# A mixture-of-experts stage rewritten: routing weights spread as bfloat16 pieces, weights loaded during attention, the next pass's front between gate/up products, loops written out

### Which function is being tuned?

```python
x = x + ga * _L1_attn_ref(h, ...)            # out @ Wo + bo at its end
h = _layernorm(x) * (1 + cb) + sb
# _L1_ffn_ref, H = 256, F = 176, E = 8, TOPK = 2
logits = x @ gate_w
probs = jax.nn.softmax(logits); topw, sel = jax.lax.top_k(probs, TOPK)
topw = topw / jnp.sum(topw, axis=-1, keepdims=True)
combine = jnp.sum(jax.nn.one_hot(sel, E) * topw[..., None], axis=1)
g = jnp.einsum('th,ehf->etf', x, w_gate)
u = jnp.einsum('th,ehf->etf', x, w_up)
a = jax.nn.silu(g) * u
y = jnp.einsum('etf,efh->eth', a, w_down)
out = jnp.einsum('eth,te->th', y, combine)
x = x + gb * out
```

### What does the change do?

The attention loop of every engine is written out. A new object `Ffn1Weights` lives through attention: its loads are issued in unit 1, and in unit 2 GpSimd multiplies the output projection and down weights by the gates, for each batch, and adds the gated output bias to x. `ffn1_phase` is written out for its four passes and takes tiles in pairs of one batch. The next pass's front stands inside the steps of the present one. Its normalisation and modulation run on ScalarE. The routing weights go as three bfloat16 pieces, stacked on 24 rows, against an expansion matrix in bfloat16. The down products of steps 0 to 8 of two tiles come ahead of the wait for the last two steps.

```diff
         def turns(eng, body):
-            for u in range(BUF):
-                body(u, u, True, u >= 1, u >= 2)
-            with eng.Fori(0, (UNITS - BUF) // BUF) as j:
-                for p in range(BUF):
-                    body(j * BUF + (BUF + p), p, True, True, True)
-            for u in range(UNITS - (UNITS - BUF) % BUF, UNITS + 2):
-                body(u, u % BUF, u < UNITS, u <= UNITS, True)
+            for u in range(UNITS + 2):
+                body(u, u % BUF, u < UNITS, 1 <= u <= UNITS, u >= 2)
...
+                if u == 1:
+                    sh.f1.load(sp, A)
...
+                if u == 2:
+                    sh.f1.fold(pool, sh)
...
+    def load(self, sp, A):
+        for dst, src in ((self.w_o[B - 1][:], A["a_wo"]), (self.b_o[B - 1][:], A["a_bo"].to_broadcast([P, DIM])), (self.w_r[:], A["f1_router"]),
+                         (self.iota[:], A["f1_iota"]), (self.w_d[B - 1][:], A["f1_wd"]), (self.w_g[:], A["f1_wg"]), (self.w_u[:], A["f1_wu"])):
+            sp.dma_start(dst, src).then_inc(self.loaded, 16)
+        for j in range(PARTS):
+            sp.dma_start(self.expand_f[j * E8:(j + 1) * E8, :], A["f1_expand"]).then_inc(self.loaded, 16)
+
+    def fold(self, pool, sh):
+        pool.wait_ge(self.loaded, 16 * self.LOADS)
+        pool.tensor_copy(self.expand[:], self.expand_f[:]).then_inc(self.folded, 1)
...
+        for b in range(B):
+            attn_gate, ffn_gate = sh.gate[:, 1, 0, b, :], sh.gate[:, 1, 1, b, :]
+            pool.tensor_tensor(self.w_o[b][:], self.w_o[B - 1][:], attn_gate.unsqueeze(1).to_broadcast([P, KT, DIM]), ALU.mult).then_inc(self.folded, 1)
...
+            for f in range(FT):
+                pool.tensor_tensor(self.w_d[b][:, f, :], self.w_d[B - 1][:, f, :], ffn_gate, ALU.mult).then_inc(self.folded, 1)
...
+            for c in range(CH):
+                pool.tensor_tensor(sh.x[:, c, b, :], sh.x[:, c, b, :], self.b_o[b][:], ALU.add).then_inc(self.folded, 1)
...
+            def spread(it, f):
+                if f >= 2:
+                    pe.wait_ge(ccp, it * FT + f - 1)
+                elif f == 0:
+                    pe.wait_ge(ct_sb, it + 1)
+                pe.matmul(bank[f % 2][:], wt.expand[:, f * P:(f + 1) * P], comb_t[:], start=True, stop=True).then_inc(mm_c, 1)
...
+            for it in range(ITS):
+                more = it + 1 < ITS
+                a, b = 2 * it + 2, 2 * it + 3
+                gate_up(it, 0)
+                gate_up(it, 1)
+                turn_weights(it)
+                spread(it, 0)
+                spread(it, 1)
+                for f in range(2, FT):
+                    spread(it, f)
+                    gate_up(it, f)
+                    if more:
+                        if f == 2:
+                            turn_attended(a)
+                        if f == 3:
+                            project_attended(a)
+                        if f == 5:
+                            turn_normed(a)
+                        if f == 6:
+                            route(a)
+                            turn_attended(b)
+                        if f == 7:
+                            project_attended(b)
+                        if f == 9:
+                            turn_normed(b)
+                if more:
+                    route(b)
+                pe.wait_ge(ccp, (it + 1) * FT)
+                pe.wait_ge(hd, it * FT + EARLY)
+                contract(it, 1, range(EARLY))
+                contract(it, 0, range(EARLY))
                 pe.wait_ge(hd, (it + 1) * FT)
+                contract(it, 1, range(EARLY, FT))
+                contract(it, 0, range(EARLY, FT))
+                if more:
+                    pe.wait_ge(lg, 2 * it + 4)
+                contract(it, 2, range(FT))
+                contract(it, 3, range(FT))
...
+            def add_attended(p):
+                q = p % 2
+                dve.wait_ge(mm_o, p + 1)
+                dve.tensor_tensor(both(p), front_banks(p)[1][:].rearrange("p (t d) -> p t d", t=2), both(p), ALU.add).then_inc(x3, 1)
...
+                for f in range(FT + 1):
+                    if f < FT:
+                        gate_part(it, f)
+                    if f > 0:
+                        hidden(it, f - 1)
+                    if more:
+                        if f == 4:
+                            add_attended(a)
+                        if f == 7:
+                            choose(a)
+                        if f == 8:
+                            add_attended(b)
+                        if f == 9:
+                            combine(a)
+                if more:
+                    choose(b)
+                    combine(b)
```

More of the change, by code:

```diff
@@ L1863, with __init__ @@
 FT = E8 * FF // P
+ITS = NT // 4
+EARLY = FT - 2
+class Ffn1Weights:
+    def __init__(self, sb, sem):
+        self.w_o = [sb(f"f1_wo{b}", [P, KT, DIM]) for b in range(B)]
+        self.b_o = [sb(f"f1_bo{b}", [P, DIM]) for b in range(B)]
+        self.w_r = sb("f1_router", [P, KT, E8])
+        self.w_g = sb("f1_wg", [P, KT, FT * P])
+        self.w_u = sb("f1_wu", [P, KT, FT * P])
+        self.w_d = [sb(f"f1_wd{b}", [P, FT, DIM]) for b in range(B)]
+        self.expand_f = sb("f1_expand_f", [PARTS * E8, FT * P])
+        self.expand = sb("f1_expand", [PARTS * E8, FT * P], BF16)
+        self.ident = sb("f1_ident", [P, P], BF16)
+        self.iota = sb("f1_iota", [P, E8])
+        self.loaded, self.folded = sem("f1_loaded"), sem("f1_folded")
+    LOADS = 7 + PARTS
+    def load(self, sp, A):
[7 more added lines that the diff above has]
+        pool.tensor_copy(self.expand[:], self.expand_f[:]).then_inc(self.folded, 1)
+        pool.tensor_copy(self.ident[:], sh.masks[:, 0:P]).then_inc(self.folded, 1)
+        for b in range(B):
+            attn_gate, ffn_gate = sh.gate[:, 1, 0, b, :], sh.gate[:, 1, 1, b, :]
+            pool.tensor_tensor(self.w_o[b][:], self.w_o[B - 1][:], attn_gate.unsqueeze(1).to_broadcast([P, KT, DIM]), ALU.mult).then_inc(self.folded, 1)
+            pool.tensor_tensor(self.b_o[b][:], self.b_o[B - 1][:], attn_gate, ALU.mult).then_inc(self.folded, 1)
+            for f in range(FT):
+                pool.tensor_tensor(self.w_d[b][:, f, :], self.w_d[B - 1][:, f, :], ffn_gate, ALU.mult).then_inc(self.folded, 1)
+            pool.wait_ge(self.folded, 2 + (b + 1) * (2 + FT) + b * CH)
+            for c in range(CH):
+                pool.tensor_tensor(sh.x[:, c, b, :], sh.x[:, c, b, :], self.b_o[b][:], ALU.add).then_inc(self.folded, 1)
+        pool.wait_ge(self.folded, self.FOLDS)
+    FOLDS = 2 + B * (2 + FT + CH)
@@ L1870, in sb @@
             return ctx.enter_context(nc.sbuf_tensor(name, shape, dt))
[L1872 to L1892, removed]
@@ L1901, in ffn1_phase @@
-        mm_g, mm_u, mm_c, tanh, sl, ccp, prod, hd, mm_y, yg, x4, stored = (
-            sem("f1_" + n) for n in ("mm_g", "mm_u", "mm_c", "tanh", "sl", "ccp", "prod", "hd", "mm_y", "yg", "x4", "stored"))
-        S = LnSems(sem, "f1")
-        block = ctx.enter_context(nc.Block())
[L1905 to L1917, removed]
+        wt = sh.f1
@@ new lines, in ffn1_phase @@
+        att_t = [sb(f"f1_att{q}", [P, KT, 2 * P]) for q in range(2)]
+        stats = [[sb(f"f1_st{q}{t}", [P, 6]) for t in range(2)] for q in range(2)]
+        mean_var = [sb(f"f1_mv{q}", [P, 2, 2]) for q in range(2)]
+        rstd = [sb(f"f1_rs{q}", [P, 2]) for q in range(2)]
+        shift = [sb(f"f1_sh{q}", [P, 2]) for q in range(2)]
+        normed = [sb(f"f1_nm{q}", [P, 2, DIM]) for q in range(2)]
+        minus = sb("f1_minus", [P, 2])
+        h_all = [sb(f"f1_h{i}", [P, KT, 4 * P]) for i in range(2)]
@@ new lines, in ffn1_phase @@
+        logits = [sb(f"f1_logits{q}", [P, 2, E8]) for q in range(2)]
+        top = [sb(f"f1_top{q}", [P, 2, 8]) for q in range(2)]
+        idx = [sb(f"f1_idx{q}", [P, 2, 8], U32) for q in range(2)]
+        idx_f = [sb(f"f1_idxf{q}", [P, 2, 8]) for q in range(2)]
+        gap = [sb(f"f1_gap{q}", [P, 2, 1]) for q in range(2)]
+        odd = [sb(f"f1_odd{q}", [P, 3, 2]) for q in range(2)]
+        comb = [sb(f"f1_comb{q}", [P, 2, 2, E8]) for q in range(2)]
+        comb_p = [sb(f"f1_combp{i}", [P, 4, PARTS, E8], BF16) for i in range(2)]
@@ new lines, in ffn1_phase @@
+        comb_t = sb("f1_combt", [PARTS * E8, 4 * P], BF16)
+        g_tanh = [sb(f"f1_gt{p}", [P, 4 * P]) for p in range(2)]
+        silu = [sb(f"f1_silu{p}", [P, 4 * P]) for p in range(2)]
+        act_c = [sb(f"f1_c{p}", [P, 4 * P]) for p in range(2)]
+        hid = sb("f1_hid", [P, FT, 4 * P])
+        bank = [ctx.enter_context(nc.psum_tensor(f"f1_b{k}", [P, 512], F32)) for k in range(8)]
+        (minus_set, att_ps, att_sb, mm_o, x3, st, mv, var, neg, pw, sft, nrm, trn, h, mm_r, lg, tops, idxs, idf, gaps, ex, rt, cmb, cadd,
+         cp, ct_ps, ct_sb) = (
+            sem("f1_" + n) for n in ("minus", "attps", "attsb", "mmo", "x3", "st", "mv", "var", "neg", "pw", "sft", "nrm", "trn", "h", "mmr", "lg",
```

(346 more changed lines are left out.)

108 lines of the change are left out of this document (1 added, 107 removed).

### What did one profiled run look like?

The page is one execution under the profiler, slowest core; times in us unless marked ns, Lnnn a source line. Parts: engine busy times, 40 slices in busy tenths (PEclk is TensorE's granted clock), DMA queues, the critical chain, the costliest instruction groups (busy, mean ns, idle before and its releaser), DMA issues. The chain is left out here.

```text
span 4312.6 us, 97405 instructions
## 1 busy us (share of the span) xinstructions
PE 3955.9 (92%) x29300; PEld 2214.5 (51%) x29300; DVE 3379.6 (78%) x7312; ACT 3000.0 (70%) x9812; POOL 998.7 (23%) x1600
## 2 busy tenths in 40 slices
PE   5699999999999999999999999965599999996999
PEld 4366666666666666666666666654223223232455
DVE  4788888888888888888888888845688778782333
ACT  0588888888888888888888888831077667674211
POOL 1133333333333333333333333311000000000211
PEclk7899999999999999999999999976699999998999
DMA  2110111110110101101111111000110000001000
GB/s 77 38 36 25 35 30 30 35 34 30 35 30 30 35 25 39 35 25 35 30 30 37 33 30 35 25 12 19 32 15 16 17 17 21 16 8 45 5 5 10
DMA packets 146521, 120.11 MB, mean 28 GB/s; under 512 B 55873, under 2 KB 122945, under 8 KB 146002
## 3 DMA queue, kind: packets, MB, share of 16 engines
q1 hardware_dynamic: 146386, 118.45, 9.6%
HBM read 74.45 MB, written 6.29 MB: 19 GB/s over the span
## 5 line engine op out<-in xcount | busy, mean ns | idle before, releaser
L1783 ACT ACTIVATE probs<-s_ps 128x512 f32<-128x512 f32 x1024 | 556.6, 598 | 288.1 <-PE s_ps L1717 281.9
L1855 DVE TENSOR_REDUCE row_max<-m_ps 128x1 f32<-128x1024 f32 x512 | 607.6, 1216 | 112.0 <-PE m_ps L1706 112.0
L1002 DVE SCALAR_TENSOR_TENSOR conv<-raw,taps,conv 128x512 f32<-128x512 f32 x768 | 550.3, 745 | 0.0
L1239 POOL TENSOR_TENSOR gated<-o,z_silu 128x512 f32<-128x512 f32 x128 | 162.3, 1268 | 1604.0 <-DVE o L1109 1591.2
L540 PE MATMUL bank<-h_res,w_qkv 128*128 (+1 forms) x1024 | 510.5, 622 | 11.7 <-DMA w_qkv<-in_L_attn_W_qkvz 8.8
L1058 DVE COPY_PREDICATED z_neg<-block_masks_sb,bank 128x512 f32<-128x512 int32 x512 | 374.5, 732 | 145.2 <-PE bank L618 135.3
L879 ACT ACTIVATE r_blk<-bank 32x128 f32<-32x128 f32 x1536 | 405.4, 264 | 13.4
L1717 PE MATMUL s_ps<-q_rows,k_rows 99*128 99x512 bf16 x1024 | 317.5, 387 | 34.8 <-issue 20.9
L1706 PE MATMUL m_ps<-k_rows,q_rows 96*128 96x512 bf16 x1024 | 286.6, 396 | 42.0 <-DMA k_rows<-ones_row 30.1
L1717 PEld LDWEIGHTS s_ps<-q_rows,k_rows 99*128 99x128 bf16 x1024 | 98.8, 97 | 359.2 <-ACT probs L1783 224.1
L715 PE MATMUL bank<-w_out,o_t 128*128 (+1 forms) x1024 | 277.8, 394 | 0.8 <-ACT o_t L928 0.8
(11 more groups left out here) (263 smaller groups left out, 8646.6 us busy)
## 6 DMA issues: line engine op xcount, KB each, us to landing
h_in<-h_res SPq DMA_DIRECT2D x128, 256.0 KB, 2.6
decay<-gate_sums SPq DMA_DIRECT2D x128, 256.0 KB, 3.4
q_rows<-qk_rows SPq DMA_DIRECT2D x288, 32.0 KB
w_qkv<-in_L_attn_W_qkvz SPq DMA_DIRECT2D x16, 512.0 KB, 3.7
w_z<-in_L_attn_W_qkvz SPq DMA_DIRECT2D x16, 256.0 KB, 2.8
w_out<-in_L_attn_W_out SPq DMA_DIRECT2D x16, 256.0 KB, 3.3
wmod<-in_L_wmod SPq DMA_DIRECT2D x2, 1536.0 KB, 8.1
qk_rows<-qk_parts SPq DMA_DIRECT2D x16, 192.0 KB, 2.2
```

The source lines that it names most:

```text
L1002: dve.scalar_tensor_tensor(conv[j][:, a], src, w, conv[j][:, a], ALU.mult, ALU.add).then_inc(dve_conv, 1)
L1783: act.activation(probs[slot % 2][:, h, :], ring(u, p, ("s", slot, h))[:], ACT.Exp, scale=float(HD) ** -0.5).then_inc(exp, 1)
L1855: dve.tensor_reduce(row_max[hq][:, t % 16:t % 16 + 1], m_ps[t % 2][:], AX.X, ALU.max).then_inc(red, 1)
```

### What were the times without the change?

| what | value |
|---|---|
| device time, median of 3 (lowest to highest) | 4306.17 us (4306.15 to 4310.77) |
| the profiled execution, its span | 4314.4 us, 4312.6 us |
| TensorE, VectorE, ScalarE, GpSimd busy, of the span | 92%, 78%, 70%, 23% |
| TensorE busy from 3400 to 3800 us, inside attention | 376.33 of 400 us, granted clock 0.98 |
| last write of the attended rows ends | 3929.19 us |
| first gate product of passes 0, 1, 2, 3 | 3965.83, 4052.67, 4141.51, 4230.28 us |
| down products of the last pass end | 4307.7 us |
| from 3925 to 3946 us, DMA | 63% busy, 227 GB/s; 4.78 MB from 3925 to 3950 us |
| VectorE busy from 4053 to 4142 us | 32.50 us, TensorE 83.07 us, granted clock 0.94 |

### Faster or slower?

Faster: a run takes 2.6% less time than it did.

The kernel after takes 4194.25 us (median; 4190.52 to 4200.1), the kernel before 4306.31 us in the same rounds: a ratio of 0.9739, 95% interval 0.9722 to 0.9755, or 112 us less.

The account below looks back on a forecast made before the run. TensorE was taken to bound both places where the change acts. Attention 20, weight load 16, first front 3 and passes 40 us sum to 79 us: 4306 - 79 = 4227 us, range 4196 to 4258.

Parts of the forecast that it names:

- writing out the attention loops: Attention: TensorE's three long pauses, taken for the jumps back, should lose most of their 20.9 us: 20 us.
- Weight load and first front: Between the last attended row and the first gate product: 16 us from the load's wait, 3 us from the front.
- the load's wait: After attention: the weight load holds every engine until 3945.9; loaded in unit 1, this wait goes, 16 us.
- the load and GpSimd's folding: In attention: both should hide; a unit lasts about 48 us, the load about 16.
- The passes: The four passes: 10.5 us gained in each of three and 8.5 in the last, 40 us.
- the spread: Steps of a pass: the bfloat16 spread product takes 0.26 us, from 1.05; eight steady steps lose 6.3 us.
- the wait of the front between the down products: From first down product to the next pass's gate product, 30.6 us: 4 us of waiting goes.
- 6.3 + 4 + 1.8 - 2: Pass with a front: spread 6.3, waiting 4 and tail 1.8 us gained, VectorE delay 2 us charged; written as 10.5.
- spread and tail: Each pass: eight steady steps lose 6.3 us by the shorter spread; two early tiles hide the 1.8 us tail.
- the group that I took to stay at half speed: Gate/up group behind the chain from routing weights to first hidden tile: stays at 6.73 us in place of 3.63.
- VectorE's front work: Passes: VectorE's work for the front delays a step, charged at 2 us a pass.
- The other side: Written-out code stalls 5 us in each of 18 attention units, GpSimd's folding slows VectorE: about 4320 us; slower 0.02.

### Why was the prediction wrong?

- **The forecast.** Faster, 4306 to 4227 us, range 4196 to 4258. Measured 4194.25 us: the direction was right, the gain was 112 us where 79 were forecast. About three quarters of the difference is one term.

- **The term that was mis-sized: writing out the attention loops, forecast at 20 us, measured at 45.** The step was "written out, attention should lose most of these 20.9 us", that sum being TensorE's three visible pauses. With nothing but the attention loops written out, the kernel before fell from 4308.6 to 4267.3 us, and by the timeline attention lost 46 us. Two things were left out.
  - A pause costs more than its idle time. The three halves with a jump were 9.4 us longer on average than their neighbours, for pauses of 6.6 to 7.2 us. After the pause TensorE ran at the lower clock, granted 0.50 (eight value products in 1.94 us in place of 1.06), and from its end to the next transposition took 6.5 to 7.8 us in place of 4.8. With TensorE's loop alone written out these halves fell from about 33.6 to 25.5 us, and the kernel took 4284.4 us.
  - Every turn of the loop was slow, not only its end. A half unit took 24.2 us inside the loop and 23.5 us in the units that were already written out. VectorE wrote the attended rows to an address taken from registers: four products with register operations between them took 0.87 us in place of 0.48 us and started 0.24 to 0.43 us late, and TensorE's next score bank waited for it. The two together, 0.6 or 0.8 us, are what each half was longer. With VectorE's loop alone written out the kernel took 4292.8 us, and the halves without a jump took 23.5 us.
  - Both could be read beforehand. The kernel before holds written-out and looped units side by side, and the difference in their lengths is the loop's price. I took TensorE's busy share, 376 of 400 us, for proof that only the pauses were to be had.
  - On jumps, the page "Runtime: NRT & Kernel Launch" of the Trainium skill (section "Instruction fetch mechanics") says that a taken branch to a target outside the pages held makes the engine fetch them before it goes on. The trace goes with it so far: pauses of 7.19, 6.62 and 7.13 us, with nothing else waited for, just at the three jumps, none with TensorE written out; and in each pause the DMA engines carried six packets of instructions, 0.07 MB, and nothing else (four packets, 0.05 MB, with VectorE's loop alone written out). Whether TensorE waited for these packets no run here shows.

- **Weight load and first front, forecast 19 us, measured 20.7.** That the load's wait would go was right: TensorE's first transposes come 0.5 us after the last attended row, before 17.1 us. From there to the first gate product the first front fell from 19.5 to 15.4 us, 4.1 where I had 3. That the load and GpSimd's folding would hide was right, up to 0.8 us in one half unit.

- **The passes, forecast 40 us, measured 44.4.** The account held in the main: the spread fell from 1.05 to 0.32 us (I had 0.26), the wait of the front between the down products went (30.6 us to 19.1), the front's TensorE work went into the steps. Putting the spread (and the transposition of its pieces) back to float32 alone brought 25 us of the 44 back by the timeline, 21 us by the medians, so TensorE does bound the steps.
  - My terms do not add up to what I wrote: 6.3 + 4 + 1.8 - 2 is 10.1 us for a pass with a front and 6.3 + 1.8 is 8.1 for the last, 38.4 us and not 40.
  - The middle passes gained 13.3 us each. Without the front's work, the stretch from the first gate product to the first down product lost 10.0 us (58.2 to 48.2) where spread and tail had 8.1. In part that is the group that I took to stay at half speed, which fell from 6.73 to 5.40 us. Between the down products the waiting that went is 4.2 us where I had 4, and VectorE's front work delayed a pass by 0.9 us where I charged 2.
  - Pass 0 gained only 7.7 us. Its first two gate/up groups took 9.79 us in place of the 6.87 of later passes, at a granted clock of 0.52 from 3898 to 3904 us: TensorE had come out of the serial front at the lower clock. And before it had been 2.0 us shorter than the middle passes. So part of the near hit of 40 is luck: pass 0 gave 2.8 us less than forecast, the other three together 7.3 us more.
  - Writing out the loop over the passes shows no gain of its own. In the kernel before, the first and last pass stood outside that loop, and the same stretch took 57.9 and 58.1 us there and 58.2 us inside it.

- **The tail, not in the sum, 2.4 us.** The gates are folded into the weights, so one addition follows the last down product in place of a product and an addition.

- **The other side did not come.** I gave stalls of written-out code, 5 us a unit, as the strongest risk. Nearly all written-out units take 23.5 us a half, and none shows such a stall.

- **The range.** It was drawn around terms that I had rows for, and had no room for a whole term at twice its size. The term with the thinnest evidence, the price of the attention loop, should have widened it towards the fast side.

### What carries over to other kernels?

Where a hardware loop has its first and last turns written out, compare the length of a turn inside with one outside: the difference, times the turns, plus the excess of the turns that jump, is what writing out is worth, and it was twice the pauses here. Ask of every wait in the loop whether the writer's address comes from registers; one VectorE group of four small products, 0.4 us longer and 0.2 to 0.4 us later, set back a TensorE that was 94% busy. A pause of TensorE is to be charged with the slow products behind it too.

### What did the runs show of the hardware?

- A jump back in TensorE's stream of three attention units cost 6.6 to 7.2 us without work, and about 9 us in all with the lower clock behind it (granted 0.50 for about 3.6 us after the first). Six packets of instructions, 0.07 MB, were the only DMA traffic in each pause. With TensorE written out and the other engines still looping, the three half units with a jump kept 1.2 to 1.4 us each.
- A VectorE instruction with a register address was hardly slower itself (192 against 181 ns), but register operations of 46 to 265 ns stood between them.
- A product of 8 rows against 512 columns in float32 and one of 24 rows in float32 both took 1.05 us in the steps; three bfloat16 pieces of 8 rows each, stacked to 24, took 0.32 us.
